# Earlier routing of tiles 10 and 11, and a scatter rate of one row block a step for tiles 8 to 11

## Chip, cores and metric

One core of one Trainium2 chip. The metric is the device time of one execution in microseconds (us); a kernel's time is the median of its runs. Engines: PE is TensorE (matmul; PEld its weight loads), DVE is VectorE, ACT is ScalarE, POOL is GpSimd, SP is SyncE, which here only issues DMAs.

## What is computed

The input x is 32 sequences of 256 tokens of 128 values. The reference, cut to what matters:

```python
xn = layernorm(x)*ln_w + ln_b
u  = xn @ Ws.T + bs + xn @ Wi.T + bi             # 16 state values a token
h_t = tanh(h_(t-1) @ A.T + u_t)                  # serial, 256 steps, 32 sequences at once
y  = (H @ Wo.T + bo) * sigmoid(xn @ Wg.T + bg) + x
x1 = layernorm(x + y)
scores = softmax(x1 @ gate_w.T)                  # 8 experts; the 2 best of scores + gate_b
o  = sum over the 2 experts e of  scores[e] * (silu((x1 @ w1[e]+b1) * (x1 @ w3[e]+b3)) @ w2[e] + b2)
z  = the same for a shared expert, weight 1
out = layernorm(x1 + o + z)
```

## The kernel before, in words

The 256 time steps are cut into 16 **tiles** of 16 steps (512 tokens each, four blocks of 128 rows). The code of every engine is written out by one loop over **slots** n, `for n in range(BEGIN, END)`. While n is 0 to 255, slot n is also step n of the recurrence: a matmul on PE (L1349, `pu<-hT,aT`) and a tanh on ACT (L654, `hT<-pu`). A slot is a place in each engine's program, no time: an engine goes on as soon as its own waits allow. `AT` gives, for each piece of work of a tile (load, norms, `og`, `x1`, `second`, logits, ...), the slot relative to 16 times the tile's number.

Tiles are **routed** in groups of two (`GROUPS`). `ROUTE` and `ROUTE_LATE[last tile]` place the pieces of a group's routing in slots relative to the last tile: on DVE top, exp, score, best, take, choose (lines 841 to 908), then place and weigh (912 to 938), on ACT one tanh (L688), on PE the ranking (`rank`, lines 1249 to 1256). The result is, for each of the group's 8 row blocks and each of its two chosen experts, a column of 128 row numbers (`place_i`) and a gain. The pieces called table, ends, sums, passed, jumped, pages and rest are issued only for the group that ends in tile 9 and for the last group (`closes(b)`), where they make the tables of pages.

POOL then **scatters** (`scatter_in`, L572): one indirect DMA for each row block and choice, 16 for a group, each writing 128 rows of 130 values from `x1` into `xs` in HBM, sorted by expert. `scatters(n)` places scatter i of a group in slot first + int(i / rate), with `RATE` by the group's last tile and 0.5 (one in two slots) by default. Ahead of the first scatter POOL waits for the gain and for the copies of `x1`; ahead of every later one it waits, while n is below 256, until n steps of the recurrence are done:

```python
                for b, i in scatters(n):
                    if i and n < STEPS * TILES:
                        g.wait_ge(h_ready, n)
                    scatter_in(b, i)
```

From slot 250 on comes a stream of **units**: 71 **pages** of 256 sorted rows, each one expert's work, with 19 half tiles of the shared expert among and behind them, 90 units in all. SP loads a page's rows (`xp<-xs`, L482) and its expert's weights (`wp<-packed`, L487, 320 KB). PE turns the rows (L1431), ACT evicts them (`xpT`, L693), PE does `w3`, `w1`, `wb` (L1277, 1282, 1287), ACT and DVE the gated product and the silu, PE the two down projections (L1294, 1295), DVE scales the result (`yp`, L1100), and POOL scatters it to `ys` (L579, two indirect DMAs a page). In one slot PE's order is step, down projections, tile work, turning, up projections, so the last six steps (slots 250 to 255) stand between the first pages. The first page load waits for the first phase's table and for all scatters of tiles 0 to 9; the load of page 33 waits for all the scatters. On SP the first page load (slot 246) stands behind the copies of tile 13's `x1` (L523 and 525, slot 242), which wait for that tile's second norm. Behind the units the outputs are summed, normed and stored, from about 591 us on.

What the change and the prediction touch: `ROUTE_LATE[11]` and `RATE` (near line 64), `scatters`, `scatter_in` (L572), the routing on DVE, the two SP loads, and the step (L1349, L654).

Of the kernel before, what the change touches and what calls it, by code (L numbers as in the profile page):

```python
# [6 lines left out]
def rnn_gate_moe_block(nc, x, Ws, bs, Wi, bi, Wo, bo, Wg, bg, ln_w, ln_b, A,  # L7
# [55 lines left out]
    ROUTE = dict(top=46, tanh=48, exp=49, score=51, best=53, take=55, choose=57, rank=61, place=63, weigh=66, count=65, table=67, ends=67, sums=72, passed=75, jumped=75, pages=78, rest=80, scatter=66)  # L63
    ROUTE_LATE = {
        9: dict(top=46, tanh=47, exp=48, score=50, best=52, take=54, choose=56, rank=61, place=63, weigh=65, count=65, table=67, ends=67, sums=72, passed=75, jumped=75, pages=78, rest=80, scatter=65),
        11: dict(top=46, tanh=48, exp=50, score=52, best=54, take=56, choose=59, rank=65, place=67, weigh=70, count=70, table=71, ends=71, sums=71, passed=71, jumped=71, pages=71, rest=73, scatter=71),
        13: dict(top=44, tanh=45, exp=46, score=46, best=47, take=47, choose=48, rank=49, place=50, weigh=50, count=50, table=50, ends=50, sums=50, passed=50, jumped=50, pages=50, rest=52, scatter=52),
        15: dict(top=28, tanh=28, exp=29, score=29, best=30, take=30, choose=31, rank=32, place=32, weigh=33, count=33, table=34, ends=35, sums=36, passed=37, jumped=38, pages=40, rest=40, scatter=34)}

    RATE = {9: 0.5, 11: 2, 13: 2, 15: 2}  # L70

    PAD_AT, PAGES_FROM = 277, 250
    LOOK = 4
# [15 lines left out]
    def routed(what, b):  # L89
        k = GROUPS[b][-1]  # L90
        return STEPS * k + ROUTE_LATE.get(k, ROUTE)[what]
# [132 lines left out]
    def scatters(n):  # L224
        found = []
        for b, tiles in enumerate(GROUPS):
            first = routed("scatter", b)
            rate = RATE.get(tiles[-1], 0.5)
            if n >= first:
# [6 lines left out]
    with ExitStack() as ctx:  # L236
        def sb(name, shape, dt=fp32):
            return ctx.enter_context(nc.sbuf_tensor(name, shape, dt))
# [4 lines left out]
        def sem(name):  # L243
# [56 lines left out]
        top, best = sb("top", [P, J, 8]), sb("best", [P, J, 8])  # L300
# [4 lines left out]
        place = sb("place", [P, 2, J])  # L305
        place_i = [sb(f"place_i{i}", [P, 2, J], int32) for i in range(NB)]
        hot, won = sb("hot", [P, 2, J, E]), sb("won", [P, 2, J, E])
        count, over, whole = sb("count", [1, E]), sb("over", [1, E]), sb("whole", [1, E])
# [10 lines left out]
        rest, left = sb("rest", [1, E]), sb("left", [1, 2 * E])  # L319
# [8 lines left out]
        passed, jump = ([wp[i][0:1, 0:PAGES[0] * E].rearrange("p (j e) -> p j e", e=E),  # L328
                         weights[0:1, 2 * i:2 * i + 2, :].rearrange("p a f -> p (a f)")[:, 0:PAGES[1] * 2 * E].rearrange("p (j e) -> p j e", e=2 * E)]
                        for i in range(2))  # L330
# [1135 lines left out]
```

## Time and profile before

| | |
|---|---|
| three runs | 635.14, 642.03, 635.20 us; median 635.2 us |
| profiled execution | 630.66 us, of it 628.9 us from the first to the last instruction (the span) |
| busy | PE 489.8 us (78%), DVE 351.1 (56%), ACT 339.2 (54%), POOL 300.2 (48%) |
| granted PE clock | 0.885 of full speed on average |
| scatters into `xs` (L572) | 128, 124.9 us of POOL |
| scatters into `ys` (L579) | 142, 142.8 us of POOL |
| steps of the recurrence | 256, the first tanh at 12.5 us, the last at 266.6 us |

PE has the largest share, but that is a mean over stages: up to about 250 us the serial recurrence, then the page stream, then sums and stores. Times in rows are us from the start of the span. "remote" and "another core or an unknown queue" stand for a wait whose releaser the trace does not show (there is one core here); "issue" is idle time in which the engine waited for nothing that the profile shows.

### The profile page before, as it was taken

What the parts mean: (1) busy time and instruction counts of PE and PEld (TensorE: products, weight loads), DVE (VectorE), ACT (ScalarE), POOL (GpSimd) and SP (SyncE); (2) the same over time, 40 slices, a digit from 0 to 9 for tenths busy, and PEclk for the clock granted to TensorE, in tenths of its full rate; (3) what the DMA queues carried; (4) which work ended last, traced back from release to release, by engine and by line L of the source; (5) the groups of instructions that cost most, each with busy time, mean ns of one, the idle gap of its engine ahead of it and who ended that gap; (6) DMA issues with size and microseconds to landing.
All of it is one profiled execution on the core that took longest, in us unless ns stands there. A gap on an engine that the chain in (4) does not pass through costs nothing.

```text
span 628.9 us, 11180 instructions
## 1 busy us (share of the span) xinstructions
PE 489.8 (78%) x2842; PEld 379.4 (60%) x2842; DVE 351.1 (56%) x1562; ACT 339.2 (54%) x870; POOL 300.2 (48%) x331
## 2 busy tenths in 40 slices
PE   5789988889897983786767857788897887787862
PEld 3557656666665662665556745677785676576631
DVE  6256878686867782554326434353443355657763
ACT  4647765666665741533334423466665555666553
POOL 3001055556565646436752566545555566654042
PEclk9969997898888986888778866899999899989897
DMA  3761122222222125742353335545566577641573
GB/s 91 157 217 45 57 69 77 76 81 77 80 77 75 53 79 142 205 133 80 100 153 109 119 108 152 145 139 165 152 164 177 157 226 224 201 132 31 196 237 115
DMA packets 58228, 79.81 MB, mean 127 GB/s; under 512 B 11182, under 2 KB 37803, under 8 KB 58166
## 3 DMA queue, kind: packets, MB, share of 16 engines
q1 hardware_dynamic: 49516, 62.17, 34.7%
q0 software_dynamic: 8640, 16.93, 7.8%
q8 instruction: 24, 0.39, 0.3%
q14 instruction: 38, 0.31, 0.2%
q10 hardware_dynamic: 10, 0.00, 0.0%
HBM read 47.85 MB, written 25.84 MB: 117 GB/s over the span
## 4 chain that ended last, share of the span: by engine, by line
PE 45%; DVE 13%; another core or an unknown queue 12%; issue 11%; ACT 10%; DMA 3%; SPq 2%; DVEq 1%; POOL 1%; ACTq 0%; POOLq 0%
PE pu L1349 8%; PE py L1294 6%; PE p L1277 5%; PE py L1295 4%; PE p L1282 4%; PE ph L1287 3%; DVE z L1074 3%; ACT hT L654 2%; PE pm L1408 2%; DVE yp L1100 2%; ACT t3a L633 2%; DVE z L1079 2%; PE pt L1431 2%; PE pm L1365 2%
## 5 line engine op out<-in xcount | busy, mean ns | idle before, releaser
L579 POOL DMA_INDIRECT ys<-yp,xp x142 | 142.8, 1006 | 129.6 <-DVE yp L1100 89.9
L572 POOL DMA_INDIRECT xs<-x,place_i x128 | 124.9, 976 | 90.0 <-ACT hT L654 39.0
L654 ACT ACTIVATE hT<-pu,bu 16x32 f32<-16x32 f32 x256 | 78.8, 308 | 87.3 <-PE pu L1349 71.0
L1349 PEld LDWEIGHTS pu<-hT,aT 128*66 128x66 f32 x512 | 60.8, 152 | 77.3 <-ACT hT L654 46.1
L1349 PE MATMUL pu<-hT,aT 128*66 128x32 f32 x512 | 81.9, 248 | 27.4 <-ACT hT L654 17.7
L645 ACT ACTIVATE hid<-z 128x512 f32<-128x512 f32 x103 | 64.8, 629 | 58.9 <-DVE z L1079 47.6
L1294 PE MATMUL py<-wp,hid 128*128 128x128 f32 x284 | 62.2, 303 | 33.0 <-DVE yp L1100 15.0
L1074 DVE SCALAR_TENSOR_TENSOR z<-p,wp,t3a 128x256 f32<-128x256 f32 x71 | 34.3, 484 | 84.8 <-ACT t3a L633 43.4
L1294 PEld LDWEIGHTS py<-wp,hid 128*128 128x128 f32 x284 | 49.1, 206 | 49.7 <-DVE yp L1100 21.5
L693 ACT ACTIVATE xpT<-pt 128x256 f32<-128x256 f32 x71 | 27.2, 384 | 64.2 <-remote 53.0
L1295 PE MATMUL py<-wp,hid 128*128 128x128 f32 x284 | 58.5, 290 | 0.0
L1277 PE MATMUL p<-xpT,wp 128*128 128x256 f32 x142 | 47.7, 421 | 8.0 <-issue 4.9
L1287 PE MATMUL ph<-xpT,wp 128*128 128x256 f32 x142 | 48.0, 423 | 3.8 <-DVE z L1079 2.2
L1100 DVE TENSOR_TENSOR yp<-py,xp 128x256 f32<-128x256 f32 x71 | 29.5, 416 | 37.7 <-remote 32.2
L1282 PE MATMUL p<-xpT,wp 128*128 128x256 f32 x142 | 48.1, 423 | 1.6 <-issue 1.5
L560 POOL TENSOR_TENSOR rstd_in<-ve_in,neghalf 128x4 f32<-128x4 f32 x16 | 16.4, 1027 | 67.5 <-DVE ve_in L789 67.4
L638 ACT ACTIVATE t3b<-ph,wp 48x256 f32<-48x256 f32 x71 | 33.5, 472 | 26.6 <-remote 15.1
L1294 PE MATMUL py<-weights,hid 128*128 128x128 f32 x128 | 30.6, 324 | 21.8 <-DVE yp L1100 17.5
L1295 PEld LDWEIGHTS py<-wp,hid 128*128 128x128 f32 x284 | 46.5, 206 | 0.0
L1079 DVE SCALAR_TENSOR_TENSOR z<-ph,wp,t3b 48x256 f32<-48x256 f32 x71 | 33.8, 476 | 17.4 <-issue 10.2
L633 ACT ACTIVATE t3a<-p,wp 128x256 f32<-128x256 f32 x71 | 33.4, 471 | 15.6 <-remote 9.1
L1431 PE MATMUL pt<-ident,xp 128*128 128x128 f32 x142 | 30.4, 300 | 10.1 <-ACT xpT L693 8.0
(272 smaller groups left out, 997.0 us busy)
## 6 DMA issues: line engine op xcount, KB each, us to landing
wp<-packed SPq DMA_DIRECT2D x71, 320.0 KB
xp<-xs SPq DMA_DIRECT2D x71, 130.0 KB
weights<-ys SPq DMA_DIRECT2D x16, 512.0 KB
xt<-in_L_attn_x SPq DMA_DIRECT2D x16, 256.0 KB
x<-x SPq DMA_DIRECT2D x16, 256.0 KB, 2.7
packed<-weights SPq DMA_DIRECT2D x1, 2560.0 KB, 8.6
ys<-yp,xp POOLq DMA_INDIRECT x142
yb<-x SPq DMA_DIRECT2D x16, 128.0 KB, 2.5
```

What stands on the lines that cost most here:

```text
L572: g.indirect_dma_start(out=xs[:, :], out_offset=bass.IndirectOffsetOnAxis(ap=place_i[b % NB][:, c, t * Q + q:t * Q + q + 1], axis=0), in_= ...
L579: g.indirect_dma_start(out=ys[:, :], out_offset=bass.IndirectOffsetOnAxis(ap=xp[j % NX][:, h, DEST:DEST + 1].bitcast(int32), axis=0), in_= ...
L645: nc.scalar.activation(hid[u % NH][:, :], z[u % 2][:, :], ACT.Silu).then_inc(hid_ready, 1)
L654: nc.scalar.activation(hT[k % 2][0:N, c], pu[k % 2][0:N, c], ACT.Tanh, bias=bu[:, 0:1]).then_inc(h_ready, 1)
L1074: nc.vector.scalar_tensor_tensor(out=z[u % 2][:, 0:PAGE], in0=p1[:, 0:PAGE], scalar=packed_of(u)[:, BIAS:BIAS + 1], in1=t3a[u % 2][:, :], ...
L1079: nc.vector.scalar_tensor_tensor(out=z[u % 2][0:REST, PAGE:2 * PAGE], in0=ph[0:REST, 0:PAGE], scalar=packed_of(u)[0:REST, BIAS + 2:BIAS + ...
L1277: nc.tensor.matmul(p3[:, 0:PAGE], w[:, W3A:W3A + P], src, start=True, stop=True).then_inc(w3_ps, 1)
L1282: nc.tensor.matmul(p1[:, 0:PAGE], w[:, W1A:W1A + P], src, start=True, stop=True).then_inc(w1_ps, 1)
L1287: nc.tensor.matmul(ph[:, 0:PAGE], w[:, WB:WB + P], src, start=True, stop=True).then_inc(wb_ps, 1)
L1294: nc.tensor.matmul(o, hid[u % NH][:, h * P:(h + 1) * P], w[:, W2A:W2A + D], start=True, stop=False)
L1295: ins = nc.tensor.matmul(o, hid[u % NH][:, PAGE + h * P:PAGE + (h + 1) * P], w[:, W2B:W2B + D], start=False, stop=True)
L1349: nc.tensor.matmul(pu[k % 2][0:NARROW, step_cols(t)], aT[:, :], before, start=False, stop=True, skip_group_check=True).then_inc(h_ps, 1)
```

## The change

Two tables of slots change, and nothing else: no instruction is added, removed or altered.

```diff
     ROUTE_LATE = {
...
-        11: dict(top=46, tanh=48, exp=50, score=52, best=54, take=56, choose=59, rank=65, place=67, weigh=70, count=70, table=71, ends=71, sums=71, passed=71, jumped=71, pages=71, rest=73, scatter=71),
+        11: dict(top=44, tanh=45, exp=46, score=48, best=49, take=51, choose=53, rank=57, place=59, weigh=61, count=61, table=62, ends=62, sums=62, passed=62, jumped=62, pages=62, rest=62, scatter=61),
...
-    RATE = {9: 0.5, 11: 2, 13: 2, 15: 2}
+    RATE = {9: 1, 11: 1, 13: 2, 15: 2}
```

In absolute slots (tile 11 starts at slot 176, tile 9 at 144):

| | before | after |
|---|---|---|
| tiles 8 and 9, 16 scatters | slots 209 to 239, one in two slots | slots 209 to 224, one a slot |
| tiles 10 and 11, top to choose | 222 to 235 | 220 to 229 |
| rank, place, weigh | 241, 243, 246 | 233, 235, 237 |
| tiles 10 and 11, 16 scatters | slots 247 to 254, two a slot | slots 237 to 252, one a slot |
| all units, page loads, sums | | the same slots |

## Rows read from the trace of the kernel before

**Rows 1.** The page, part 4: shares of the chain that ended last

```profile
PE 45%; DVE 13%; another core or an unknown queue 12%; issue 11%; ACT 10%; DMA 3%; SPq 2%; DVEq 1%; POOL 1%; ACTq 0%; POOLq 0%
```

**Rows 2.** Stretches, tanh of a step (L654) alone: start:end, length, ACT busy (count), PE clock, DMA share, GB/s

```profile
56.02:68.18 12.16, 4.94 (x16) 1.00 0.19 56
87.69:94.90 7.21, 1.76 (x6) 0.97 0.28 83
102.58:107.50 4.92, 1.56 (x6) 1.00 0.35 96
118.21:123.20 4.99, 1.54 (x5) 1.00 0.32 93
133.04:139.30 6.26, 1.52 (x5) 0.97 0.31 87
151.20:159.90 8.70, 3.43 (x12) 1.00 0.27 80
162.71:168.70 5.99, 1.47 (x5) 1.00 0.31 88
192.46:201.00 8.54, 1.85 (x7) 0.96 0.13 42
202.47:216.26 13.79, 4.93 (x17) 0.83 0.23 73
216.26:228.51 12.25, 3.69 (x12) 0.86 0.23 67
...
236.06:249.13 13.07, 1.23 (x4) 0.70 0.54 153
249.13:270.64 21.51, 1.53 (x5) 0.74 0.68 188
```

**Rows 3.** The same stretches, scatters into xs (L572) alone: POOL busy (count)

```profile
87.69:94.90 7.21, 4.94 (x5) 0.97 0.28 83
102.58:107.50 4.92, 2.95 (x3) 1.00 0.35 96
118.21:123.20 4.99, 2.95 (x3) 1.00 0.32 93
133.04:139.30 6.26, 3.92 (x4) 0.97 0.31 87
151.20:159.90 8.70, 5.03 (x6) 1.00 0.27 80
162.71:168.70 5.99, 3.92 (x4) 1.00 0.31 88
192.46:201.00 8.54, 4.88 (x5) 0.96 0.13 42
...
236.06:249.13 13.07, 8.65 (x9) 0.70 0.54 153
249.13:270.64 21.51, 5.79 (x6) 0.74 0.68 188
```

**Rows 4.** POOL in order of time: start, us, line, operands [idle before <-releaser]

```profile
203.47 0.96 POOL L572 DMA_INDIRECT xs<-x,place_i  x1 [1.47 <-DVE x L938]
...
234.77 0.98 POOL L572 DMA_INDIRECT xs<-x,place_i  x1 [3.83 <-DVE x L938]
...
237.32 0.96 POOL L572 DMA_INDIRECT xs<-x,place_i  x1 [0.31 <-issue]
```

**Rows 5.** The chain that ended last, in order of time: start, us, what

```profile
242.28 6.83 another core or an unknown queue
```

**Rows 6.** PE in order of time: the turning of og for tile 13 (slot 229)

```profile
220.71 1.05 PE L1236 MATMUL pu<-ident,og 128*128 128x128 f32 x4 [1.14 <-DVE og L1124]
```

**Rows 7.** SP in order of time: tile 13's copy, page 0's rows, page 2's weights

```profile
231.78 0.59 SPq L523 DMA_DIRECT2D x<-x  x1
...
234.69 0.38 SPq L482 DMA_DIRECT2D xp<-xs  x1
...
246.90 0.01 SPq L487 DMA_DIRECT2D wp<-packed  x1
```

## The prediction

> **What bounds the kernel now.** I read the chain of waits first. PE carries less than half of it, and 12% is a wait whose releaser the trace does not show, with 11% idle for nothing that it shows [rows 1]. One of the longest pieces of that kind, 6.83 us, stands where the change is made, at 242 us, in step 250 of the recurrence [rows 5]. So the next view is the step alone, by stretches, and beside it the scatters alone in the same stretches [rows 2, 3]. The reader is to see three things there. With no scatter and the full clock, 16 steps take 12.16 us, 0.76 us each. With scatters 1.45 us apart (6 in 8.70 us, the stretch from 151.20) 12 steps take 8.70 us, which is no more. Where scatters follow each other with nothing between them, the steps get long. Such a run goes at 0.96 us and 0.31 us of gap, 1.27 us a scatter [rows 4]. The six runs of 3 to 5 scatters (the stretches from 87.69, 102.58, 118.21, 133.04, 162.71 and 192.46) hold 24 scatters and 34 steps in 37.9 us; 34 clean steps would be 25.8, so an unbroken scatter costs the recurrence 12.1 / 24 = 0.50 us. The longest run, in the stretch from 236.06, is that of tiles 10 and 11: 9 scatters, and only 4 steps in 13.07 us, so 10.0 us lost, 1.1 us a scatter, and the PE clock falls to 0.70 on average. What bounds this part is therefore the recurrence, and what lengthens it is the run, not the number, of scatters. Why PE and ACT stand still then, the rows do not say; that they do is enough for the sum.
>
> **The change part by part.** Nothing is added or removed; the question is how long a slot takes while POOL has one scatter in each. POOL can go no faster than 1.27 us [rows 4], and its wait on the step stops it from being ahead. The steps, at 0.76 us, run away from POOL at first; then a run arises, the steps slow down, POOL catches up and has to wait for the step, and the run is broken. So I expect both to settle near one period. The lower bound is a slot of 0.76 us (the scatters hold nothing up), the upper one 0.76 + 1.1 = 1.86 us (each costs what it does in the longest run). I take 1.35 us, between POOL's own 1.27 and the 1.45 at which the rows show no harm, since those are the nearest rows with a pacing wait in them.
>
> Times below are those of the profiled execution. Step 209 starts at 202.47 us, step 225 at 216.26, step 237 at 228.51; page 0 is evicted at 249.13; the first work behind the last step (slot 256) starts on PE at 270.64 (the stretches are cut there [rows 2]).
>
> Tiles 8 and 9, slots 209 to 224. POOL gets the gain at 203.47 as before [rows 4]. 16 slots at 1.35 are 21.6 us, so step 225 comes at 224.1 instead of 216.26: +7.8 us. Bounds 0.76 to 1.86 a slot: -1.6 to +16.0.
>
> Slots 225 to 236, now without a scatter. 12 clean steps are 9.1 us. Behind a run the clock is low for a while: the stretch from 202.47 has 16 steps in 13.79 us at clock 0.83, 1.6 us over the clean tile, and I add that: 10.7 us. Before it was 12.25 [rows 2], in which PE also stood 1.14 us for DVE's og [rows 6]. So -1.5, and step 237 comes at 234.8, 6.3 us late.
>
> Slots 237 to 249, 13 scatters of tiles 10 and 11. 13 x 1.35 = 17.6 us, so slot 250 and the eviction of page 0 come at 252.4 instead of 249.13: +3.3 us in all. The 10 us that the long run cost are spent here in small coin, and a part of the same sum has already been spent on tiles 8 and 9, whose spaced scatters cost almost nothing before.
>
> From page 0 to slot 256. This took 21.51 us at clock 0.74 with 6 scatters in it [rows 2, 3]. Three of them are gone; at 0.5 to 1.1 us each that is 1.5 to 3.3, I take 2.4. PE comes to it without standing 7 us, so I give back for the clock what one tile lost at 0.83, 1.6 (bounds 0 and 3.2). That leaves 17.5 us, and slot 256 at 269.9 instead of 270.64: -0.7 us.
>
> The loads of SP. The first page load stands behind the copy of tile 13's x1, 2.9 us after it (231.78 and 234.69), and page 2's weights were issued 12.2 us behind that [rows 7]. The copy follows slot 242, now 234.8 + 5 x 1.35 = 241.6; so the first load comes at 244.5 and page 2's weights, if SP is as slow between scatters as it was, at 256.7. Page 2's up projections stand in slot 253, three slots of 17.5 / 6 behind 252.4, at about 261. The cover is 4 us and I cost the loads at nothing; without it they cost up to 4 us, all on the path, as the remaining steps queue behind that page's matmuls on PE.
>
> The routing of tiles 10 and 11 is the same work on DVE, ACT and PE, moved 2 to 9 slots. DVE was late by 1.14 us in slot 229 [rows 6], and score and best now come ahead of that tile's og (slot 227), while ACT's routing tanh follows top by one slot and not two: if DVE falls behind, the ACT program, the step in it too, waits. The cover is the 7.8 us by which the steps come later there. I take 0; without the cover, up to twice 1.14, 2.3 us.
>
> From slot 256 on every instruction has its old slot, the scatters of tiles 12 to 15 start where they did, and the page stream is followed by sums that need its end. So what slot 256 gains passes on: -0.7 us. The profiled execution's 630.66 us becomes 630.0; it stands 4.5 us below the median of the runs, 635.2, so the median becomes 634.5. A measurement of this kernel can tell about 2% from no change, 12.7 us: I forecast no change.
>
> **Rivals.**
>
> The run is not broken. One scatter a slot keeps POOL busy for nearly all of 32 slots, and each costs what it costs in the stretch from 236.06, a slot of 1.86 us. Over the 29 slots up to slot 250 that is 29 x 0.51 = 14.8 us more than my sum: 649 us. For it: runs of 4 and 5 cost more a scatter than runs of 3. Against it: in that long run two scatters were allowed a slot, so POOL never had to wait for the step until the tenth. The kernel is slower than before from 1.37 us a slot on, and by over 2% from 1.81.
>
> The scatters are not what holds up the steps; the first page loads, beside which the long run fell, or DVE are. Then a slot stays at 0.76, 41 steps from 209 bring slot 250 to 233.7, the first load comes no sooner than about 231, so some 3 us of waiting for page 0, and slot 256 at 233.7 + 3 + 17.5 = 254.2, 16.4 us sooner: 619 us. Against it: five of the six runs are over by 168.70, 66 us ahead of the first page load [rows 2, 3, 7]. The Trainium skill has a rule that would make it so: SBUF — State Buffer, section "SBUF: two separate sides", says that engine ports and DMA ports are disjoint and that PE and ACT wait for nobody there, so DMAs would not lengthen a step. By that rule the time would be this rival's; the trace disagrees, with 0.50 us lost for each unbroken scatter.
>
> DVE and the loads both lose their cover: 2.3 + 4 us, 641 us. That is still no change by the bound above.
>
> **How the numbers follow.** Forecast and third rival together 0.80, the unbroken run 0.12, the free scatters 0.08. The likeliest case's own range: a slot of 1.27 to 1.5 us is -2.3 to +4.4, the stretch to slot 256 2.5 either way, late loads and DVE up to +6.3, so 630 to 648. I extend it downwards halfway to the second rival: 624 to 648. By the bound (622.5 and 647.9): faster 0.08, same 0.79, slower 0.13.
>
> **What would show it.** Right: 16 steps from 209 take 19 to 24 us; the scatters of tiles 8 to 11 are 1.3 to 1.5 us apart with waits on the step among them; no stand of 6.8 us near slot 250; slot 256 within 6 us of 270. Wrong: steps of 0.7 us under a POOL that issues without a break, or steps near 2 us with POOL still unbroken; a w3 of page 1 or 2 that waits for its weights; ACT waiting for top in slot 221; or a page stream behind slot 256 that is longer or shorter than before by more than 5 us.

## The result, and the profile after

The changed kernel takes 642.0 us, median of 26 runs (634.67 to 651.54), against 634.16 us for the kernel before, run beside it (26 runs, 628.71 to 642.93): a ratio of 1.010, 95% interval 1.007 to 1.013. Ratios here and below compare only the executions that lie within 1.5% of the fastest of the same kernel, since some of every kernel's come out longer. The changed kernel is slower by 1.0%, less than the 2% that the text ahead calls a change, but on the other side of zero from the 0.7 us that it forecast. The profiled execution has a span of 635.7 us (628.9 before).

The first view of the changed kernel is the tanh of the step alone, by the stretches of the sum: slots 209 to 224, 225 to 236, 237 to page 0's eviction, and from there to slot 256. The columns are those of [rows 2].

```profile
203.70:228.28 24.58, 4.94 (x17) 0.71 0.20 62
228.28:239.62 11.34, 3.71 (x12) 0.73 0.14 38
239.62:262.84 23.22, 4.32 (x14) 0.68 0.42 119
262.84:281.55 18.71, 1.53 (x5) 0.77 0.76 216
```

The same stretches with the scatters into xs (L572) alone, as in [rows 3]:

```profile
203.70:228.28 24.58, 15.41 (x16) 0.71 0.20 62
...
239.62:262.84 23.22, 14.23 (x15) 0.68 0.42 119
262.84:281.55 18.71, 1.18 (x2) 0.77 0.76 216
```

The lengths stand against these of before, cut at the same slots:

| stretch | before | forecast | after |
|---|---|---|---|
| start of step 209 | 202.47 | the same | 203.70 (+1.2) |
| slots 209 to 224 | 13.79 | 21.6 | 24.58 |
| slots 225 to 236 | 12.25 | 10.7 | 11.34 |
| slot 237 to page 0's eviction | 20.62 | 17.6 | 23.22 |
| from there to slot 256 | 21.51 | 17.5 | 18.71 |
| slot 256 to the end of the span | 358.26 | the same | 354.15 |

A slot with a scatter took 24.58 / 16 = 1.54 and 23.22 / 13 = 1.79 us, not 1.35. The tanh itself did not get longer (4.94 us for 17 here, 4.93 in [rows 2]); it started late. The 1.2 us at the head say nothing: fourteen kernels of this study have the same program up to there and reach step 209 between 201.1 and 205.1 us.

POOL in order of time shows how late the runs were broken; it answers to [rows 4].

```profile
211.10 0.96 POOL L572 DMA_INDIRECT xs<-x,place_i  x1 [0.31 <-issue]
212.36 0.96 POOL L572 DMA_INDIRECT xs<-x,place_i  x1 [0.30 <-issue]
213.63 0.96 POOL L572 DMA_INDIRECT xs<-x,place_i  x1 [0.30 <-issue]
216.76 0.96 POOL L572 DMA_INDIRECT xs<-x,place_i  x1 [2.17 <-ACT hT L654]
...
225.79 0.96 POOL L572 DMA_INDIRECT xs<-x,place_i  x1 [0.30 <-issue]
...
254.47 0.96 POOL L572 DMA_INDIRECT xs<-x,place_i  x1 [0.30 <-issue]
256.63 0.96 POOL L572 DMA_INDIRECT xs<-x,place_i  x1 [1.21 <-issue]
259.57 0.96 POOL L572 DMA_INDIRECT xs<-x,place_i  x1 [1.98 <-ACT hT L654]
```

The eight scatters of slots 209 to 216 started between 204.69 and 213.63 and the eleven of slots 237 to 247 between 241.73 and 254.47, 1.26 to 1.31 us apart, with nothing on POOL between them but one iota of 0.17 us in each run. POOL stood only behind them, 2.17 us ahead of 216.76 and 1.21 us ahead of 256.63; both scatters start 0.27 us behind the end of the tanh that they need. ACT's side is this, in order of time:

```profile
208.75 0.31 ACT L654 ACTIVATE hT<-pu,bu 16x32 f32<-16x32 f32 x1
...
211.88 0.31 ACT L654 ACTIVATE hT<-pu,bu 16x32 f32<-16x32 f32 x1 [2.59 <-remote]
...
216.18 0.31 ACT L654 ACTIVATE hT<-pu,bu 16x32 f32<-16x32 f32 x1 [3.75 <-remote]
...
226.81 0.31 ACT L654 ACTIVATE hT<-pu,bu 16x32 f32<-16x32 f32 x1 [1.34 <-PE pu L1349]
```

The steps ran ahead to step 214 at 208.75, then stood 2.59 and 3.75 us, and the step came back 1.6 us after the run's last scatter had ended on POOL (213.63 + 0.96 = 214.59, to 216.18).

Not every close run does this. The eight scatters of slots 217 to 224 went just as close, from 216.76 to 225.79 with gaps of 0.30 us and one of 0.46, and the steps passed beside them without a long stand: ACT's longest idle time ahead of a tanh there is the 1.34 us of the last row. Cut at step 217 (217.01), the first eight slots took 13.31 us, 1.66 each, and the last eight 11.27 us, 1.41 each, the latter at a granted clock of 0.65. Only for these eight slots is the forecast of one period of 1.35 us near.

The chain of waits has the same stands, and that of the second run, and answers to [rows 5]:

```profile
209.29 2.57 another core or an unknown queue
...
212.43 3.73 another core or an unknown queue
...
248.00 8.05 issue
...
256.60 2.37 another core or an unknown queue
```

The shares of the whole chain [rows 1] hardly moved:

```profile
PE 43%; another core or an unknown queue 13%; DVE 13%; ACT 12%; issue 11%; DMA 2%; SPq 2%; DVEq 1%; POOL 1%; ACTq 0%; POOLq 0%
```

The side terms that were costed at nothing: PE's turning of og no longer waits for DVE [rows 6], ACT's routing tanh waited 0.26 us for DVE, and page 0's rows were issued 3.0 us behind tile 13's copy, page 2's weights 13.6 us behind those [rows 7]; no w3 of a page waited for weights. PE, ACT and SP in order of time:

```profile
232.51 1.10 PE L1236 MATMUL pu<-ident,og 128*128 128x128 f32 x4
```

```profile
223.06 0.26 ACT L688 ACTIVATE ex_th<-ex_ls 128x64 f32<-128x64 f32 x1 [0.26 <-DVE row_max L845]
```

```profile
242.92 0.59 SPq L523 DMA_DIRECT2D x<-x  x1
...
245.96 0.05 SPq L482 DMA_DIRECT2D xp<-xs  x1
...
259.58 0.34 SPq L487 DMA_DIRECT2D wp<-packed  x1
```

### The profile page after: what moved, and what is told of

Read it like the earlier page. It is cut to its first block, busy times and chain, and to the rows that moved or that the text cites. A ratio compares the mean times of both kernels' runs of the same rounds, so it can differ in the third digit from the quotient of the medians.

```text
span 635.7 us, 11180 instructions
## 1 busy us (share of the span) xinstructions
PE 490.7 (77%) x2842; PEld 382.1 (60%) x2842; DVE 350.7 (55%) x1562; ACT 339.3 (53%) x870; POOL 298.5 (47%) x331
## 4 chain that ended last, share of the span: by engine, by line
PE 43%; another core or an unknown queue 13%; DVE 13%; ACT 12%; issue 11%; DMA 2%; SPq 2%; DVEq 1%; POOL 1%; ACTq 0%; POOLq 0%
PE pu L1349 8%; PE py L1294 5%; PE p L1277 4%; PE py L1295 4%; DVE z L1074 3%; PE p L1282 3%; ACT hT L654 3%; PE ph L1287 2%; PE pm L1408 2%; ACT t3a L633 2%; DVE z L1079 2%; DVE yp L1100 2%; PE pm L1365 2%; PE pt L1431 2%
## 5 line engine op out<-in xcount | busy, mean ns | idle before, releaser
L579 POOL DMA_INDIRECT ys<-yp,xp x142 | 140.7, 991 | 135.0 <-DVE yp L1100 97.1
L572 POOL DMA_INDIRECT xs<-x,place_i x128 | 125.3, 979 | 94.8 <-DVE x L938 33.8
L654 ACT ACTIVATE hT<-pu,bu 16x32 f32<-16x32 f32 x256 | 78.9, 308 | 105.5 <-PE pu L1349 70.3
L1349 PEld LDWEIGHTS pu<-hT,aT 128*66 128x66 f32 x512 | 64.6, 159 | 90.5 <-ACT hT L654 55.2
L1349 PE MATMUL pu<-hT,aT 128*66 128x32 f32 x512 | 83.5, 252 | 40.6 <-ACT hT L654 24.6
L1294 PE MATMUL py<-wp,hid 128*128 128x128 f32 x284 | 61.9, 302 | 40.1 <-DVE yp L1100 20.5
L1294 PEld LDWEIGHTS py<-wp,hid 128*128 128x128 f32 x284 | 47.9, 202 | 57.0 <-DVE yp L1100 27.8
L1277 PE MATMUL p<-xpT,wp 128*128 128x256 f32 x142 | 46.9, 415 | 6.6 <-issue 5.0
L1100 DVE TENSOR_TENSOR yp<-py,xp 128x256 f32<-128x256 f32 x71 | 29.5, 416 | 39.0 <-remote 35.2
L1282 PE MATMUL p<-xpT,wp 128*128 128x256 f32 x142 | 47.0, 416 | 2.3 <-issue 1.6
L1287 PE MATMUL ph<-xpT,wp 128*128 128x256 f32 x142 | 45.8, 406 | 3.6 <-DVE z L1079 2.5
L1295 PEld LDWEIGHTS py<-wp,hid 128*128 128x128 f32 x284 | 46.2, 205 | 0.0
L633 ACT ACTIVATE t3a<-p,wp 128x256 f32<-128x256 f32 x71 | 33.4, 470 | 13.9 <-remote 6.3
L1079 DVE SCALAR_TENSOR_TENSOR z<-ph,wp,t3b 48x256 f32<-48x256 f32 x71 | 33.8, 476 | 12.1 <-ACT t3b L638 8.0
L1294 PEld LDWEIGHTS py<-weights,hid 128*128 128x128 f32 x128 | 21.5, 206 | 25.9 <-DVE yp L1100 19.7
```

The source lines that it names most:

```text
L572: g.indirect_dma_start(out=xs[:, :], out_offset=bass.IndirectOffsetOnAxis(ap=place_i[b % NB][:, c, t * Q + q:t * Q + q + 1], axis=0), in_= ...
L579: g.indirect_dma_start(out=ys[:, :], out_offset=bass.IndirectOffsetOnAxis(ap=xp[j % NX][:, h, DEST:DEST + 1].bitcast(int32), axis=0), in_= ...
L654: nc.scalar.activation(hT[k % 2][0:N, c], pu[k % 2][0:N, c], ACT.Tanh, bias=bu[:, 0:1]).then_inc(h_ready, 1)
L1079: nc.vector.scalar_tensor_tensor(out=z[u % 2][0:REST, PAGE:2 * PAGE], in0=ph[0:REST, 0:PAGE], scalar=packed_of(u)[0:REST, BIAS + 2:BIAS + ...
L1277: nc.tensor.matmul(p3[:, 0:PAGE], w[:, W3A:W3A + P], src, start=True, stop=True).then_inc(w3_ps, 1)
L1282: nc.tensor.matmul(p1[:, 0:PAGE], w[:, W1A:W1A + P], src, start=True, stop=True).then_inc(w1_ps, 1)
```

## The experiments

Theory: scatters that follow each other with no more than some gap stop the steps, and one a step is such a run, since a step is shorter than a scatter. Rivals: the number of scatters costs; the routing of tiles 10 and 11 costs; the page stream sets the end whatever comes before. All kernels compute the whole reference. The first four (e1 to e4) ran together, then e5 to e8, e9 to e12, and e13 to e15; each group has its own runs of the kernel before.

Lengths from the profiled executions, cut as above. The last column is measured as the expectations do it: from the start of tile 15's last readout (`pu<-hT,woT`), 5 to 8 us behind slot 256, to the last instruction of PE, ACT, DVE or POOL.

| kernel | ratio, 95% interval | 209-224 | 225-236 | 237 to page 0 | to slot 256 | stream |
|---|---|---|---|---|---|---|
| before | 1 | 13.8 | 12.3 | 20.6 | 21.5 | 346.1 |
| after | 1.010 (1.007, 1.013) | 24.6 | 11.3 | 23.2 | 18.7 | 342.3 |
| e1_rate_only | 1.017 (1.004, 1.030) | 25.0 | 10.3 | 20.5 | 21.1 | 342.4 |
| e2_slow_rate | 1.003 (0.998, 1.008) | 15.3 | 11.2 | 24.4 | 17.7 | 346.2 |
| e3_gap | 0.996 (0.991, 1.002) | 13.2 | 17.8 | 14.0 | 21.8 | 344.8 |
| e4_half_rate | 1.001 (0.996, 1.006) | 14.6 | 13.0 | 12.0 | 17.5 | 354.6 |
| e5_before_gap | 0.993 (0.987, 0.999) | 14.0 | 11.7 | 15.1 | 19.9 | 346.1 |
| e8_small_gap | 1.007 (1.002, 1.011) | 23.5 | 10.6 | 23.4 | 17.6 | 345.0 |
| e12_mid_gap | 1.025 (1.017, 1.032) | 25.0 | 10.2 | 21.2 | 20.4 | 345.8 |
| e15_gap_256 | no verdict (623 to 640 us) | 18.5 | 12.3 | 13.3 | 22.2 | 345.7 |
| e6_gap_all | 0.960 (0.955, 0.964) | 15.4 | 16.3 | 15.2 | 20.4 | 321.3 |
| e9_before_gap_all | 0.932 (0.927, 0.938) | 14.0 | 11.6 | 14.8 | 20.5 | 314.4 |
| e14_rate_gap_all | 0.918 (0.911, 0.926) | 13.9 | 14.0 | 11.2 | 20.0 | 302.7 |
| e11_gap_every | 0.939 (0.931, 0.948) | 16.8 | 15.9 | 15.5 | 20.1 | 318.7 |
| e13_before_gap_every | 0.899 (0.893, 0.904) | 13.4 | 12.7 | 15.1 | 18.1 | 305.4 |

**Rate alone, and the rate taken back.** To the kernel before:

```diff
-    RATE = {9: 0.5, 11: 2, 13: 2, 15: 2}
+    RATE = {9: 1, 11: 2, 13: 2, 15: 2}
```

> Of the change only the rate of tiles 8 and 9, one scatter a slot; the routing and the rate of tiles 10 and 11 as before. Theory of the run (an unbroken run of scatters, 1.27 us apart, lets the steps go for some 4 us and then stops them until about 1.6 us after its last scatter; a pause of 0.46 us between scatters prevents it): the 16 steps from 209 take 24 to 25 us instead of 13.8, the long run of tiles 10 and 11 stays as it was, so slot 256 is 9 to 10 us later than before and the time 1.2 to 1.6% above before. Theory of the number (each scatter costs the recurrence about 0.5 us wherever it stands): the same scatters stand ahead of slot 256, so the time stays within 0.3% of before.

To the changed kernel:

```diff
-    RATE = {9: 1, 11: 1, 13: 2, 15: 2}
+    RATE = {9: 0.5, 11: 1, 13: 2, 15: 2}
```

> The change without the rate of tiles 8 and 9: they keep one scatter in two slots, tiles 10 and 11 keep the earlier routing and one scatter a slot from slot 237. Theory of the run: the steps from 209 to 237 take the 26 us of before, the steps from 237 to the first page 20 to 24 us, and the stretch from there to slot 256 under 19, so slot 256 comes 0 to 4 us sooner than before and the time is 0 to 0.6% under before. Theory of the number: within 0.3% of before. Theory that the earlier routing makes DVE late: PE waits 3 us or more for og in slot 229, and the time is over before.

With the rate alone the first stretch is as long as in the changed kernel, though the routing is the old one; the tanh of e1_rate_only, by stretches:

```profile
202.03:227.00 24.97, 4.94 (x16) 0.66 0.19 59
```

Slot 256 comes 8.2 us later than before (9 to 10 expected). With the rate taken back the first stretch is 15.3 us, and the one with the run of tiles 10 and 11 takes 24.4 us, near the 23.2 of the changed kernel. So the loss of slots 209 to 224 is the rate's and not the routing's. The total of e2_slow_rate, 1.003 (0.998 to 1.008), shows no gain, where the theory expected one of 0 to 0.6%.

**Half the rate for both groups.** To the changed kernel; tiles 10 and 11 then scatter in slots 241 to 271:

```diff
-        11: dict(top=44, tanh=45, exp=46, score=48, best=49, take=51, choose=53, rank=57, place=59, weigh=61, count=61, table=62, ends=62, sums=62, passed=62, jumped=62, pages=62, rest=62, scatter=61),
+        11: dict(top=44, tanh=45, exp=46, score=48, best=49, take=51, choose=53, rank=57, place=59, weigh=61, count=61, table=62, ends=62, sums=62, passed=62, jumped=62, pages=62, rest=62, scatter=65),
...
-    RATE = {9: 1, 11: 1, 13: 2, 15: 2}
+    RATE = {9: 0.5, 11: 0.5, 13: 2, 15: 2}
```

> The earlier routing, with tiles 8 to 11 all at one scatter in two slots: tiles 8 and 9 in slots 209 to 239, tiles 10 and 11 in slots 241 to 271, their last seven or so among the pages. Theory of the run: the steps from 237 to 250 take 10 to 12 us, there is no stand of 7 us near slot 250, slot 256 comes 6 to 12 us sooner than before, and the time is 0.8 to 1.8% below before. Theory of the number: within 0.5% of before, as seven scatters move behind slot 256.

From step 209 to slot 256 it needs 57.2 us against 68.2 before (the four stretches summed), with the full clock where the long run stood:

```profile
232.12:244.12 12.00, 4.32 (x14) 1.00 0.49 137
```

And next to nothing of these 11 us arrives: the ratio is 1.001, not the 0.8 to 1.8% below before that the theory expected, and the stream is 8.4 us longer. So either the stream sets the end, or something in it is of the same kind. The scatters of tiles 12 to 15 follow each other unbroken there, among those into ys.

**The same scatters with a gap.** To the changed kernel, behind each scatter of tiles 8 to 11, a POOL memset that nothing reads. It makes POOL busier, not less busy:

```diff
+        spacer = sb("spacer", [P, 320])
...
                     scatter_in(b, i)
+                    if GROUPS[b][-1] in (9, 11):
+                        if gaps[0]:
+                            g.wait_ge(spaced, gaps[0])
+                        g.memset(spacer[:, :], 0.0).then_inc(spaced, 1)
+                        gaps[0] += 1
```

> The changed kernel with one memset of 128x320 values on POOL behind each of the 32 scatters of tiles 8 to 11, so that they stand about 1.5 us apart instead of 1.27; POOL has 12 us more to do. Theory of the run: the 16 steps from 209 take 13 to 16 us instead of 24.6, the 13 from 237 take 10 to 13 instead of 21, slot 256 comes 12 to 20 us sooner than in the changed kernel, and the time is 1 to 2% below before. Theory of the number: no sooner than the changed kernel, about 642 us or 1% above before.

POOL in order of time, then the tanh by stretches:

```profile
207.23 0.97 POOL L574 DMA_INDIRECT xs<-x,place_i  x1 [0.17 <-issue]
208.20 0.38 POOL L608 MEMSET spacer<- 128x320 f32 x1
208.74 0.97 POOL L574 DMA_INDIRECT xs<-x,place_i  x1 [0.17 <-issue]
```

```profile
201.10:214.28 13.18, 4.91 (x17) 1.00 0.23 71
214.28:232.11 17.83, 3.68 (x12) 0.65 0.19 58
```

The scatters come 1.51 us apart with 0.54 us between them, the same 16 in about the same time (202.57 to 225.47 here, 204.69 to 225.79 without), and 16 steps take 13.18 us at full clock instead of 24.58. Only eight of the 16 scatters lie beside these 16 steps, the others beside the next 12; up to step 237 it is 31.0 us against 35.9. Neither the number of scatters nor POOL's being busy stops the steps; what took the stands away is the gap. The ratio is 0.996, 1.4 hundredths below that of the changed kernel but not the 1 to 2% below before that was expected. The next stretch is 17.83 us, and what ended its longest wait on PE is a new row:

```profile
219.38 0.81 PE L1244 MATMUL pt<-ident,x 128*128 128x128 f32 x4 [2.80 <-DVE x L1162]
```

DVE is 2.80 us late with tile 13's normed x, behind the routing that now stands ahead of it, and the granted clock is 1.00 up to that wait and 0.52 from there to step 237. With it goes the cover of 7.8 us for which the prediction had put DVE's lateness at nothing.

The same memset on the long run of the kernel before (`in (11,)`):

> The kernel before, with one POOL memset (128 x 320) behind each scatter of tiles 10 and 11, so that its one long unbroken run is spaced at about 1.51 us; nothing else differs. Run theory: the 6.8 us stand near slot 250 goes, the stretch from step 237 to page 0's eviction falls from 20.6 us to 13 to 15 (14.0 in the changed kernel with this memset), and the time falls by 3 to 6 us, ratio 0.990 to 0.996, since part of any lead was given back in the page stream so far. Rival, the stand is the first page loads or DVE and not the run: the stretch stays at 19 to 21 us, ratio 1.000 or above. Rival, the page stream sets the end whatever comes before it: the stretch falls, the ratio stays within 0.997 to 1.003.

```profile
230.67:245.78 15.11, 4.34 (x14) 0.56 0.52 146
```

The stretch falls from 20.6 to 15.1 us, at the edge of what the run theory expected, and the ratio is 0.993, inside it. The stand of [rows 5] was the run.

**How large a gap.** The memset narrowed to 64, 192 and 256 columns:

> The changed kernel with a memset of 128 x 64, a fifth of the one tried, behind each scatter of tiles 8 to 11: how small a gap breaks a run. Scatters then stand some 1.35 to 1.42 us apart instead of 1.27 or 1.51. If any gap above the 0.31 us of an unbroken run serves, steps 209 to 225 take 13 to 15 us (13.2 with the larger memset, 24.6 without one) and the ratio is 0.993 to 1.000; if the steps lose time by the share of it in which scatters are under way, they take 17 to 22 us, ratio 1.000 to 1.008; if the small memset does nothing, 24 us and 1.01.

> The changed kernel with a memset of 128 x 192 behind each scatter of tiles 8 to 11, between the 64 columns that changed nothing (scatters 1.29 us apart, steps 209 to 225 in 23.5 us) and the 320 that did away with the stands (1.51 us apart, 13.2 us). Scatters come 1.35 to 1.45 us apart. If the limit lies where the paced scatters of the kernel before ran unharmed (1.42 us), steps 209 to 225 take 13 to 16 us and the ratio is 0.995 to 1.001; if it lies nearer 1.5 us, 18 to 24 us and 1.003 to 1.01.

> The changed kernel with a memset of 128 x 256 behind each scatter of tiles 8 to 11, between 192 columns (1.40 us apart, steps 209 to 225 in 25.0 us) and 320 (1.51 us apart, 13.2 us). Scatters come 1.44 to 1.47 us apart. If the limit lies below, steps 209 to 225 take 13 to 16 us and the ratio is 0.990 to 1.001; if above, 20 to 25 us and 1.005 to 1.025; steps that stand in only one of the two stretches of runs say that it lies near.

POOL of e12_mid_gap in order of time, then the first stretch of the tanh for e8_small_gap, e12_mid_gap and e15_gap_256:

```profile
207.22 0.97 POOL L582 DMA_INDIRECT xs<-x,place_i  x1 [0.16 <-issue]
208.18 0.28 POOL L569 MEMSET spacer<- 128x192 f32 x1
208.63 0.97 POOL L582 DMA_INDIRECT xs<-x,place_i  x1 [0.17 <-issue]
```

```profile
202.51:225.99 23.48, 4.91 (x16) 0.65 0.20 63
```

```profile
203.27:228.29 25.02, 4.93 (x16) 0.64 0.19 59
```

```profile
204.62:223.16 18.54, 4.94 (x17) 0.68 0.21 65
```

Scatters 1.29, 1.41, 1.46 and 1.51 us apart give 23.5, 25.0, 18.5 and 13.2 us. So it is the gap that helps, and not that there is a memset. I had put the limit at or below 1.42 us, where paced scatters ran unharmed before; that was wrong, and e12_mid_gap (25.0 us, ratio 1.025) lies above both of its expectations. At 1.41 us without a pause the steps still fall behind, at 1.46 in the first stretch and not in the second (13.3 us). The two small memsets bring nothing (1.007 and 1.025, the changed kernel 1.010). Why 1.41 us does harm here and not in [rows 2] is not settled; there one or two steps lay between the scatters and POOL waited for them.

**The gap in the page stream too.** The same lines behind each scatter of tiles 8 to 15 and behind each of the two scatters of `scatter_out`, to the changed kernel:

> The changed kernel with that memset behind each scatter of tiles 8 to 15 and behind each of the output scatters (ys), which none of the earlier runs spaced. Run theory: the long stands of the page stream (PE busy 2 to 3 us of 10 near 305 to 330 and 360 to 380) are the same thing and shrink; from slot 256 to the end 342.3 us falls to 325 to 337, and the time is 1 to 3% below that of before. Rival, the page stream is held by its loads or by POOL's own work, which grows by half a microsecond a scatter: 342 us or more, ratio 0.996 (what the memset gave behind tiles 8 to 11 alone) or above.

and to e4_half_rate, for tiles 12 to 15 and the output scatters alone:

> The kernel with the sooner routing and one row block every second step for tiles 8 to 11 (slots 209 to 240 and 241 to 271), and the memset behind each scatter of tiles 12 to 15 and behind each output scatter. It reached slot 256 with 62 us from step 209 instead of 74, and without the memsets gave back 8 us of that in the page stream, whose scatters of tiles 12 to 15 run unbroken. Run theory: the lead is kept, from slot 256 to the end 340 us or less instead of 354.6, ratio 0.97 to 0.988. Rival, the page stream cannot go ahead of its weights or of the last scatters: 350 us or more, ratio 0.995 to 1.005.

e6_gap_all: ratio 0.960, stream 321.3 us, below what the theory expected. e7_half_gap: 0.942 (0.936 to 0.948), where without the memsets it was 1.001; its profiled execution lay 1% above its median, so its stretches are left out. That the page stream sets the end by itself falls with these two: spacing its own scatters shortens it by 21 us, and e4_half_rate, whose lead it had swallowed, becomes faster than before by 5.8%.

**What is left of the change when the runs are gone.** The memsets of e6_gap_all in the kernel before, and in e1_rate_only:

> The kernel before with the memset of 128 x 320 behind each scatter of tiles 8 to 15 and each output scatter: what the change itself is worth once no run is left (the changed kernel with the same memsets gave 0.960). Theory, the change has a cost besides the runs: with the memset behind tiles 10 and 11 alone, the kernel before came from step 209 to slot 256 in 60.6 us, the changed kernel with its scatters spaced in 66.8 to 67.4, since its routing comes sooner and DVE falls behind; so the kernel before now gets there in 60 to 63 us, and the ratio is 0.945 to 0.955. Rival, without runs the two are alike: 0.956 to 0.964. Rival, the change pays once the runs are gone: above 0.964.

> The kernel before with the rate of the change (tiles 8 and 9 one row block a step) but not its routing, and the memset behind each scatter of tiles 8 to 15 and each output scatter. Theory, the sooner routing of tiles 10 and 11 is what still costs (DVE falls behind): steps 225 to 237 in 10.5 to 12.5 us (16.3 with the routing, 11.6 without either), step 209 to slot 256 in 60 to 63 us (67.4 and 60.9), ratio 0.930 to 0.942. Rival, the rate costs: 65 us or more, 0.950 or above.

The tanh by stretches of e6_gap_all, then of e14_rate_gap_all:

```profile
219.49:235.83 16.34, 3.70 (x13) 0.64 0.19 55
235.83:251.06 15.23, 4.34 (x14) 0.50 0.54 149
```

```profile
216.24:230.27 14.03, 3.67 (x13) 0.90 0.23 68
230.27:241.47 11.20, 4.31 (x14) 0.96 0.37 101
```

e9_before_gap_all gives 0.932 where the changed kernel gives 0.960, better than expected, and reaches slot 256 in 60.9 us against 67.4. e14_rate_gap_all, with the rate of tiles 8 and 9 but neither the sooner routing nor the rate of tiles 10 and 11, needs 59.1 us. So the rate of tiles 8 and 9 costs nothing once scatters are spaced, and e14_rate_gap_all also gives the cleanest sight of the gap: beside e1_rate_only, which differs by the memsets alone, steps 209 to 236 take 28.0 us and not 35.2, with all 16 scatters of tiles 8 and 9 among them in both. What is left, 8.2 us to slot 256 (6.5 against e9_before_gap_all), goes with the sooner routing together with the rate of tiles 10 and 11; no run separates these two. How it comes about is not shown either. PE waits 0.89 us for DVE's x in slots 225 to 236 of e6_gap_all, and the granted clock is lower: 0.64 and 0.50 in the rows above against 0.90 and 0.96. e9_before_gap_all, with the routing of before, has 1.00 and 0.57 there and needs 14.8 us for the second of them, so a loss like that of the second comes without the sooner routing too. The stretch 225 to 236 missed its expectation (14.0 us, 10.5 to 12.5 expected); more of the difference lies in the next one. The total, 0.918, is better than expected, and below that of e9_before_gap_all. Those two ran on different chips, and why the stream of e14_rate_gap_all is shorter (302.7 against 314.4 us) stays open.

**Every scatter spaced.** The memset behind all scatters of the program, in e4_half_rate, in the changed kernel and in the kernel before:

> The kernel with one row block every second step and memsets behind the scatters of tiles 12 to 15 and the output scatters (0.942), with the memset behind each scatter of tiles 0 to 7 too. Run theory: the six runs of 3 to 5 scatters in tiles 0 to 7 cost 12.1 us by the windows of the kernel before; the step at 209 comes 8 to 13 us sooner and the ratio is 0.920 to 0.932. Rival, short runs cost nothing by themselves and the steps of those tiles are long for another reason: step 209 where it was within 2 us, 0.938 to 0.946.

> The changed kernel with the memset behind every scatter of the program (tiles 0 to 15 and the outputs). Run theory: 12 us less than with the memsets from tile 8 on (0.960): 0.938 to 0.948, step 209 8 to 13 us sooner. Rival, short runs cost nothing: 0.956 to 0.964.

> The kernel before with the memset of 128 x 320 behind every scatter of the program. From tile 8 on it gave 0.932; behind tiles 0 to 7 it was worth 2.1 to 2.3 hundredths in the two other pairs of runs. If these add, 0.905 to 0.918, the fastest version; if the kernel is by then held by the steps themselves and by DVE, 0.920 to 0.932.

e10_half_gap_every: 0.920 (0.914 to 0.925), step 209 at 190.9 us. e11_gap_every: 0.939, step 209 at 195.1. e13_before_gap_every: 0.899, 566.97 us against 629.5, step 209 at 190.5 instead of 202.5, the fastest version and a little below what was expected. The short runs of tiles 0 to 7 cost 9.0 to 12.9 us up to step 209 (against the same kernels with memsets later alone), near the 12.1 that the windows had said. Its shares of the chain:

```profile
PE 39%; DVE 17%; POOL 17%; issue 10%; ACT 8%; DMA 3%; SPq 2%; another core or an unknown queue 1%; DVEq 0%; ACTq 0%; POOLq 0%
```

The unknown releaser falls from 12% [rows 1] to 1%, and POOL comes onto the path with 17%.

## Why the prediction was wrong, point by point

**What bounds this part.** "What lengthens it is the run, not the number, of scatters" held: with the same scatters, spaced, steps 209 to 236 take 7.3 us less (e14_rate_gap_all against e1_rate_only). That a close run does not always do it (slots 217 to 224) came out only in the changed kernel. The cost of the short runs held too, and that of the long run in part: 5.5 us of its 10 came back with the gap (e5_before_gap).

**The step that failed** is "a run arises, the steps slow down, POOL catches up and has to wait for the step, and the run is broken. So I expect both to settle near one period", 1.35 us a slot. The wait does break a run, but too late, and the prediction put the time until then at nothing. A step is 0.76 us and a scatter 1.27, so at one a slot the steps run ahead, POOL does not have to wait, and when the steps stand it still has several slots in hand. It issued eight scatters and then eleven before it had to wait, and the steps stood 2.59 and 3.75 us, then 8.05 us. In the kernel before, at one in two slots, two steps take 1.52 us, so POOL waited again and again and left 0.46 us or more between scatters in all but two places (0.35 us at 204.78, 0.30 at 219.63). One period came about in slots 217 to 224 alone. So a slot took 1.54 and 1.79 us. With 47.8 us for the 29 slots in place of 39.2 the sum to slot 256 is not -0.7 but +7.9; slots 225 to 236 (+0.6) and the stretch from page 0 to slot 256 (+1.2) make it +9.7, which is what the trace has (281.55 - 270.64 - 1.23).

Three of the signs that the prediction set spoke against it: 24.58 us for the 16 steps (19 to 24 were asked for), a stand of 8.05 us near slot 250, and slot 256 at 281.55 (within 6 us of 270). The prediction also calls 1.27 and 1.45 us "the nearest rows with a pacing wait in them"; the rows at 1.27 us have no such wait.

**The rivals.** "The run is not broken" was nearer: its slot of 1.86 us was close in the second stretch (1.79) and too long in the first (1.54), where the last eight slots went without a long stand. The reason given against it, that POOL never had to wait in the long run only because two were allowed a slot, was the mistake: at one a slot POOL went eight and eleven scatters without a wait just as well. "The scatters are not what holds up the steps" falls with e3_gap. The rule of the Trainium skill behind it (SBUF — State Buffer, section "SBUF: two separate sides": engine and DMA ports are disjoint) agrees with the trace as far as an instruction's own time goes: the tanh has 4.94 us in the stretch that took 24.58 us and 4.91 in the one that took 13.18. It did not make the scatters free: the starts were late, not the work slow. The third rival had the DVE right but in the wrong place: in the changed kernel PE did not wait for DVE's og; with the scatters spaced it waited up to 2.80 us for DVE's x (e3_gap), and the part of the change that is not the rate of tiles 8 and 9 costs up to 8.2 us, not 2.3.

**Behind slot 256** I passed the shift on unchanged. The stretch to the end came out 4.1 us shorter in the changed kernel, so the 1.2 us at the head and the 9.7 us lost by slot 256 came to 6.8 us at the end. Nothing in the prediction gave this, and that 642.0 lies no farther from the forecast 634.5 is to that extent luck. In e4_half_rate a lead of 11 us was lost. The stream holds runs of its own and gives and takes by where they fall. For single kernels that was not traced further.

**Settled and not.** Shown: the stands come beside close runs of indirect DMAs, and spacing the scatters removes them. Not shown is what holds the engines, nor why the run of slots 217 to 224 held them so little. The stands end 1.6 us behind POOL's last row in the first run and 0.6 us behind that of the second (255.43 to 256.05). The Trainium skill (Perfetto Trace Analysis, section "DMA Instruction — SWDGE (GPSIMD)") says that such a row ends when the descriptors are written, not when the data has moved. The trace agrees: the first run's last row ends at 214.59, and the DMA engines are idle from 214.6 to 215.0, busy for a share of 0.34 at 111 GB/s from 215.0 to 215.6, which is the 66.6 KB of one scatter, and idle again until 216.18. So the data had moved some 0.6 us before the tanh came, and over the whole of the two stands (208.75 to 217.01) the DMA share is 0.15. A flow of data that fills the DMA engines is not what held the steps; the rest stays open. Scatters with smaller rows were not tried.

## What to carry to other kernels

A pacing wait spaces only what is faster than its pace: compare the period of the event with that of the instruction, and if the event is shorter, the wait does nothing until the event has fallen behind. When a profile's chain has a large share with an unknown releaser, look for what runs unbroken beside it, and try a filler between those instructions before moving work: here a memset that nothing reads gave 10%, where moving the scatters about gave nothing (1.001 at best).

## What the hardware showed that was not expected

Adding 0.38 us of work behind each scatter made the kernel faster by 10.1%. The effect is sharp: 1.41 us between the starts of indirect DMAs cost 16 steps 25.0 us, 1.51 us cost them 13.2. It is not certain to come, though: eight scatters 1.27 us apart (216.76 to 225.79) left ACT idle for no more than 1.34 us ahead of a tanh. And the steps stop late: the first run began on POOL at 204.69, and four more steps of 0.71 to 1.18 us passed beside it (204.99 to 208.75) before the first stand.
